# A third sweep of the first SAGE layer begun ahead of the count layer's last sweep, its partial sums set aside in SBUF

**Profiler page.** How to read it: one execution, slowest core, us unless ns; L and a number is a source line. 1 busy time by engine, 2 the same in 40 slices (tenths; PEclk the granted TensorE clock), 3 DMA queues, 4 the chain that set the end, 5 groups by cost and what they waited for, 6 DMA issues and landing times.

```text
span 5244.2 us, 74619 instructions
## 1 busy us (share of the span) xinstructions
PE 4734.3 (90%) x25659; PEld 2544.1 (49%) x25659; DVE 1572.7 (30%) x2983; ACT 1364.7 (26%) x2522; POOL 2487.6 (47%) x1708
## 2 busy tenths in 40 slices
PE   4555555999999999999999799999999999999999
PEld 3555555444444444444555345444444444444444
DVE  9999998100000001100332003113022030220742
ACT  7999999100000111111210002102021020110410
POOL 4888888888888888888888800000000000000100
PEclk7655556999999999999999899999999999999999
DMA  9999998899999999999899886785867858668477
GB/s 343 343 337 341 327 340 224 248 331 293 297 262 295 294 284 306 269 298 288 244 272 262 210 297 195 245 268 168 296 210 228 285 167 284 218 214 286 140 238 249
DMA packets 792328, 1402.59 MB, mean 267 GB/s; under 512 B 268308, under 2 KB 513000, under 8 KB 760808
## 3 DMA queue, kind: packets, MB, share of 16 engines
q1 hardware_dynamic: 552012, 1342.89, 77.3%
q0 software_dynamic: 225792, 0.70, 7.9%
q10 hardware_dynamic: 14364, 56.99, 2.9%
HBM read 1160.09 MB, written 240.26 MB: 267 GB/s over the span
## 4 chain that ended last, share of the span: by engine, by line
PE 42%; POOL 29%; issue 7%; DVE 0%; POOLq 0%; ACT 0%; DMA 0%; ACTq 0%; SPq 0%; DVEq 0%
PE psum L1046 33%; POOL C_adj L603 22%; POOL W_adj L603 7%; PE psum L994 2%; PE psum L996 2%; PE psum L1001 1%; PE psum L998 1%; PE psum L1026 0%; POOLq L597 0%; POOL arena L577 0%; PE psum L974 0%; PE psum L1141 0%; PE psum L1157 0%; PE psum L978 0%; PE psum L1137 0%
## 5 line engine op out<-in xcount | busy, mean ns | idle before, releaser
L1046 PE MATMUL psum<-arena 128*128 128x512 f16 (+3 forms) x14014 | 3668.3, 422 | 43.5 <-DMA arena<-C_adj 30.1
L1046 PEld LDWEIGHTS psum<-arena 128*128 (+2 forms) x14014 | 1669.7, 123 | 1983.4 <-issue 872.0
L603 POOL DMA_INDIRECT W_adj<-arena x784 | 1215.6, 1550 | 279.4 <-issue 241.7
L603 POOL DMA_INDIRECT C_adj<-arena x784 | 1217.5, 1553 | 240.3 <-issue 240.3
L854 POOL TENSOR_TENSOR arena<-arena 128x512 f32 (+1 forms) x13 | 21.6, 1665 | 1693.5 <-DVE arena L1639 1693.5
L477 DVE TENSOR_SCALAR_CACHE_REDUCE arena<-arena 128x2048 bf16<-128x2048 f32 (+5 forms) x294 | 571.9, 2006 | 0.0
L551 PE MATMUL psum<-arena 128*128 (+1 forms) x6664 | 211.3, 166 | 390.0 <-ACT arena L311 322.6
L303 ACT ACTIVATE arena<-arena 128x1280 bf16<-128x1280 f32 (+4 forms) x490 | 426.6, 880 | 40.9 <-ACT arena L311 28.2
L311 ACT ACTIVATE arena<-arena 128x1280 bf16<-128x1280 bf16 (+4 forms) x490 | 424.2, 866 | 0.0
L551 PEld LDWEIGHTS psum<-arena 128*128 128x128 bf16 x6664 | 207.1, 104 | 396.1 <-issue 356.3
L1908 DVE COPY arena<-psum 128x512 f32<-128x512 f32 (+1 forms) x39 | 23.2, 653 | 1002.7 <-PE psum L1103 1002.7
(11 more groups left out here) (278 smaller groups left out, 2476.8 us busy)
## 6 DMA issues: line engine op xcount, KB each, us to landing
arena<-C_adj SPq DMA_DIRECT2D x653, 384.0 KB, 3.8
arena<-C_adj SPq DMA_DIRECT2D x441, 512.0 KB, 4.6
arena<-W_adj SPq DMA_DIRECT2D x196, 1024.0 KB, 5.2
arena<-W_adj SPq DMA_DIRECT2D x163, 768.0 KB, 4.5
arena<-C_adj SPq DMA_DIRECT2D x294, 288.0 KB, 3.7
arena<-W_adj SPq DMA_DIRECT2D x98, 832.0 KB, 5.3
W_adj<-arena SPq DMA_DIRECT2D x24, 3200.0 KB
W_adj<-arena SPq DMA_DIRECT2D x24, 3072.0 KB
```

What stands on the lines that cost most here:

```text
L603: return pool.indirect_dma_start(table, bass.IndirectOffsetOnAxis(idx[:, t:t + 1], 0), values[:, of:of + 1], None, compute_op=ALU.add)
L1046: ins = pe.matmul(psum[:, bank + b, 0:width], lhs, ring[:, slot, offset + b * BANK:offset + b * BANK + width], start=begin and part == 0, ...
```

**Old kernel.**

- time, median of 3 runs: 5249.51 us (5244.81 to 5253.94)
- the profiled execution: its time is the span: 5244.2 us
- TensorE matmul busy: 4734.3 us, 90%
- GpSimd busy: 2487.6 us, 47%
- VectorE busy: 1572.7 us, 30%
- ScalarE busy: 1364.7 us, 26%
- chain that ended last: TensorE, GpSimd: 42%, 29%
- DMA over the span: 1402.59 MB, 267 GB/s

**Computes.**

```python
# layer 0: three GCN convolutions; message sums weighted by edge_weight
h = relu(gcn(x, W1, b1)); h = relu(gcn(h, W2, b2)); x = layernorm(x + gcn(h, W3, b3) @ Wl + bl)
# layer 1: two SAGE convolutions, mean over incoming edges (counts)
def sage(x, Ws, Wn, b):
    summed = segment_sum(x[src], dst); deg = segment_sum(ones, dst)
    return x @ Ws + (summed / maximum(deg, 1)[:, None]) @ Wn + b
x = layernorm(x + sage(relu(sage(x, W1s, W1n, b1)), W2s, W2n, b2))
# layer 2: encoder, 5 GRU steps with segment_sum(m[src], dst), decoder, sigmoid
# layer 3: GCN convolution with counts
...
```

**Patch.** The SAGE sweep over blocks 9 to 12 is begun ahead as well, 41 chunks of it. The early order is now: blocks 9 to 12 in banks 0 to 3, then blocks 2 to 4 in banks 5 to 7, then blocks 5 to 8 in banks 0 to 3. While the second runs, ScalarE and VectorE copy the first one's banks, scaled, to the SBUF tile `aside`, which shares its place with tiles of the later GRU stages. In the SAGE stage the remaining eight chunks of blocks 9 to 12 start new sums, and VectorE scales each bank and adds `aside` to it. All four blocks of that sweep are then read by VectorE, where ScalarE read two.

```diff
-EARLY_LAPS = {"gcn": (4,), "sage": (5, 5)}
+EARLY_LAPS = {"gcn": (4,), "sage": (5, 5, 5)}
+EARLY_TURNS = {"gcn": (0,), "sage": (2, 1, 0)}
+SET_ASIDE = 2
...
+def set_aside(name, arg, sweep):
+    return name == "sage" and sweep == SET_ASIDE
+def on_scalar(name, arg, sweep):
+    n = sweeps_of(name, arg)[sweep][1]
+    return () if set_aside(name, arg, sweep) else range(0, n, 2)
+def on_vector(name, arg, sweep):
+    n = sweeps_of(name, arg)[sweep][1]
+    return range(0, n) if set_aside(name, arg, sweep) else range(1, n, 2)
...
+    gates_at = at[0]
+    aside = take(P, [4, BANK], F32)
+    at[0] = gates_at
     gate_r, gate_z, pre_n, new_n, diff = (take(P, [BANK], F32) for _ in range(5))
...
# sync: order of the early loads
-                    for part, (block, blocks, _) in zip(early_parts(after[0]), sweeps_of(*after)):
+                    for turn in EARLY_TURNS[after[0]]:
+                        part, (block, blocks, _) = early_parts(after[0])[turn], sweeps_of(*after)[turn]
...
# tensor
+                begin = place == 0 or set_aside(*of, sweep) and place == early_parts(of[0])[sweep]
-                chunk(c, slot, sweep, 16 * (lap + 1), place == 0, ahead.features + early_units().index(c // UC) + 1,
+                chunk(c, slot, sweep, 16 * (lap + 1), begin, ahead.features + early_units().index(c // UC) + 1,
                       of=of)
...
-                        for i_, part in enumerate(early_parts("sage")):
-                            if i_:
+                        for i_, turn in enumerate(EARLY_TURNS["sage"]):
+                            part = early_parts("sage")[turn]
+                            if i_ == 1:
                                 pe.wait_ge(s["late_kept"], 1)
                                 pe.wait_ge(s["seconds_read"], ahead.seconds + early_units().index(units[-1]) + 1)
+                            if i_ == 2:
+                                pe.wait_ge(s["aside_kept"], 4)
...
-                                early_spell(place, ahead, ("sage", 0), i_)
+                                early_spell(place, ahead, ("sage", 0), turn)
...
# scalar
+                    if (name, arg) == ("gcn", 2) and sweep == SPLIT:
+                        act.wait_ge(s["consts_set"], 1)
+                        act.wait_ge(s["chunk_used"], base.used - CHUNKS + early_parts("sage")[SET_ASIDE])
+                        for b in (0, 2):
+                            act.activation(aside[:, b, :], psum[:, b, :], ACT.Copy,
+                                           scale=down[:, 0:1]).then_inc(s["aside_kept"], 1)
...
# vector
+                            dve.wait_ge(s["chunk_used"], base.used + early_parts("sage")[SET_ASIDE])
+                            for b in (1, 3):
+                                width = block_width(EARLY_SWEEPS["sage"][SET_ASIDE][0] + b)
+                                dve.tensor_scalar(aside[:, b, 0:width], psum[:, b, 0:width], down[:, 0:1], None,
+                                                  ALU.mult).then_inc(s["aside_kept"], 1)
...
+                        elif set_aside(name, arg, sweep):
+                            ins = dve.scalar_tensor_tensor(out=to[:, c0:c0 + width], in0=psum[:, bank + b, 0:width],
+                                                           scalar=scale, in1=aside[:, b, 0:width], op0=ALU.mult,
+                                                           op1=ALU.add)
```

More of the change, by code:

```diff
@@ L786, in run_layers @@
             "sum_dve sum_act hi_set var_set std_set gates_set pre_set new_set unit_set kept dve_step " \
-            "late_own late_kept dve_stage act_stage abs_set reach_in reach_set probs_in probs_set " \
+            "late_own late_kept aside_kept dve_stage act_stage abs_set reach_in reach_set probs_in probs_set " \
             "enc_in enc_set enc_out enc_kept parts_in " \
@@ L1350, in tensor @@
                 n = sweeps_of(name, arg)[sweep][1]
-                base.sum_dve += n if wide else n // 2
-                base.sum_act += 0 if wide else (n + 1) // 2
+                base.sum_dve += n if wide else len(on_vector(name, arg, sweep))
+                base.sum_act += 0 if wide else len(on_scalar(name, arg, sweep))
                 base.used += CHUNKS
@@ L1553, in scalar @@
                         scale = 1 / LN_SCALE if feeds[1] == "ln" else down[:, feeds[1]:feeds[1] + 1]
-                        for b in range(0, n, 2):
+                        for b in on_scalar(name, arg, sweep):
                             c0, width = (first + b) * BANK, block_width(first + b)
@@ L1904, in vector @@
                         None if feeds[1] is None else down[:, feeds[1]:feeds[1] + 1]
-                    for b in range(0, n) if wide else range(1, n, 2):
+                    if set_aside(name, arg, sweep):
+                        dve.wait_ge(s["aside_kept"], 4)
+                    for b in range(0, n) if wide else on_vector(name, arg, sweep):
                         c0, width = (first + b) * BANK, block_width(first + b)
```

**Predicted.** TensorE was taken to bound the kernel where the change acts, except for one hole. From 5249.5 us, 29.2 for the hole and 2.4 for the clock came off, giving 5218; 2 us allowed made 5220, range 5211 to 5232.

**After the run.** The edit saved 0.75% of the run time.

The changed kernel takes 5212.09 us (median of 4 runs, 5203.01 to 5214.81) against 5250.8 us before (4 runs, 5244.81 to 5253.94): ratio 0.9925, 95% interval 0.9911 to 0.9939. That is 38.7 us less, by the interval 32.0 to 46.7 us.

A forecast was written before the change was run, and what follows sets the result against it.

The forecast's parts named there:

- the hole: TensorE's wait for the count table before the count layer's last sweep: 29.2 us, to be gained by the change.
- The work moved: 41 chunks at 1.42 us, 58.3 us, move from the first SAGE layer to TensorE's early phase, which then ends at 3044.7 us.
- The start of the last sweep: Count layer's last sweep: 96 matmuls took 22.88 us, 20.4 at full rate; with the clock staying up, 2.4 us gained.
- The copies and additions: Set-aside copies and four additions lie beside 50 us of matmuls and cost TensorE nothing.
- The way to a slower time: Early phase: loads fill the queues, the eight-tile ring runs dry, TensorE waits over 35 us: about 5255 us; slower: 0.03.
- The 2 us that the prediction allowed: Early phase: 2 us added to the time because shorter chunks cover the interleaved unit work less well.
- the prediction's two terms: The wait for the count table, 29.2 us, and the last sweep's clock, 2.4 us: 31.6 us gained.

**Why the prediction was right, and which terms were too small.**

**The main cause.** Before the change TensorE ran out of early work at 2984.45 us and stood still for 29.2 us, the hole, until the last counts had landed and the first tile of them was loaded. The change fills that hole with work that had to be done anyway. In the kernel after there is no such wait, and the traced span is 31.3 us shorter. With GpSimd held for 16.1 us ahead of its last batch of counts, the kernel before took 5264.04 us where it takes 5252.34, and the changed kernel 5207.19 us, no more than without the hold: the table's end had set the time, and has left the path.

**The forecast, right with little to spare.** The prediction was 5220 us, with a range from 5211 to 5232; measured were 5212.09 us, 1.1 us above the lower end. The mechanism was the one forecast, but the gain forecast was 29.5 us (from 5249.5) and the one measured 38.7 us (from 5250.8, the median with one run more), so the sum was too small, as the terms below show.

**The work moved, right; one moment misread.** The prediction put 41 chunks at 58.3 us and the start of the last sweep at 3044.7 us. The traced SAGE layer is 57.7 us shorter, and the last sweep starts at about 3042.8 us. The 1.9 us between the two moments are a slip in the reading: the prediction counted the hole back from the sweep's third matmul, at 3015.57 us, to 2986.4 us, but the hole ended with the first, at 3013.69 us. Its length, and so the gain, does not depend on that. With 33 chunks moved in place of 41 the time was 5213.27 us, the same gain; with 17, about 24 us of work and thus less than the hole, it was 5226.86 us, a gain of 25.5 us, and 5.5 us of the wait were back. So once the moved work is longer than the hole, the hole's length counts, and not how much is moved.

**The start of the last sweep, right in kind and too small: 3.9 us in place of 2.4.** The prediction counted only the 96 matmuls that took 22.88 us where full speed makes 20.4, and put the difference down to the clock. Ahead of them TensorE ran two more in 1.03 us, and between them it waited 0.84 us for the second tile. From its first matmul the sweep took 24.76 us before the change and takes about 20.9 us after it: 0.8 us of waiting and 3.0 us of slower matmuls are gone. The windows of the kernel before show the clock (us, busy time and count of TensorE matmul, weight load, VectorE, ScalarE, GpSimd, then clock, DMA share, GB/s):

```profile
3000.00:3010.00 10.00, 0.00 (x0) 0.00 (x0) 0.00 (x0) 0.00 (x0) 8.47 (x6) 0.50 0.22 0
3015.00:3018.00 3.00, 2.43 (x6) 0.89 (x7) 0.00 (x0) 0.00 (x0) 0.00 (x0) 0.50 1.01 325
3021.00:3024.00 3.00, 3.00 (x15) 1.37 (x14) 0.00 (x0) 0.00 (x0) 0.00 (x0) 1.00 1.09 385
```

The granted clock was 0.50 in the hole from 2990 us on and still 0.50 when the sweep began; from 3021 us it was 1.00, and in the kernel after it stays at 1.00 from 2920 to 3060 us. The Trainium skill (TensorE: Matmul & The Clock Gate, Part 1) has an idle array at 1.2 GHz and a busy one at 2.4 GHz. The trace agrees: 0.50 is the lower of the two, in the 29.2 us without a matmul and in the first matmuls behind them, and 1.00 the higher.

**The copies and additions, right.** The prediction took them to cost TensorE nothing. They overlap with matmuls. In the kernel after (line, engine, operation, count: shortest/median/longest ns, first to last start in us), the two copies of ScalarE and two of VectorE to the set-aside tile, and the four additions:

```profile
L1580 ACT ACTIVATE arena<-psum,arena x2: 680/684/687, 2918.7 to 2919.3; 128x512 f32<-128x512 f32 x2
L1934 DVE TENSOR_SCALAR arena<-psum,arena x2: 340/545/750, 2918.7 to 2919.3; 128x512 f32<-128x512 f32 x1, 128x128 f32<-128x128 f32 x1
L1950 DVE SCALAR_TENSOR_TENSOR arena<-psum,arena x4: 340/740/750, 3101.4 to 3103.4; 128x512 f32<-128x512 f32 x3, 128x128 f32<-128x128 f32 x1
```

No wait of TensorE from 2880 to 3200 us names any of them.

**The way to a slower time did not come.** The prediction took a DMA share of 1.02 for full queues, so that the added loads might starve TensorE. In the windows of all engines, 2900 to 2980 us, the kernel before and then the kernel after:

```profile
2900.00:2980.00 80.00, 80.00 (x373) 36.22 (x371) 0.00 (x0) 0.00 (x0) 67.18 (x46) 1.00 0.99 282
```

```profile
2900.00:2980.00 80.00, 80.00 (x393) 37.05 (x391) 1.01 (x2) 1.27 (x2) 67.05 (x46) 1.00 1.03 313
```

The transfers moved 313 GB/s where they had moved 282, TensorE was busy throughout, and GpSimd ran the same 46 instructions, 44 of them indirect writes. The 2 us that the prediction allowed, because the moved chunks are shorter and might cover the small matmuls interleaved with them less well, cannot be seen either: the early work grew by about 58.3 us for 57.7 us taken out of the SAGE layer, and its end alone lay 1.9 us apart in three traces of the kernel before (2982.6 to 2984.5 us).

**The mis-sized term: the hole, 29.2 us.** It was read from one execution and taken off the median of several. That execution was among the quickest of the kernel before: its span was 5244.2 us, and 13 later executions had spans of 5243.5 to 5256.3, median 5250.6. In two more traces of the same kernel the hole was 30.0 and 34.6 us, and in the one with GpSimd held it was 53.7 us, 37.6 without the 16.1 of the hold. The mean of the four is 32.8 us. The last sweep, from its first matmul, took 3.3 to 4.7 us longer than 20.9 us in these four traces, 3.8 on average. Together that makes an estimate of 36.6 us, inside the measured 32.0 to 46.7 us, where the prediction's two terms made 31.6. The 2.1 us between 36.6 and the 38.7 of the medians are within what four runs leave uncertain: the changed kernel's ran from 5203.01 to 5214.81 us, and the profiled one was the slowest of them. Why TensorE's arrival and the table's end vary between executions was not looked into.

**What to carry to other kernels.**

Where an engine waits for a slow producer and other work is moved into the wait, the gain is the shorter of the two, the wait or the moved work: 17 chunks of about 24 us gained 25.5 us by the medians, and 33 and 41 chunks gained the same 39 us. Size the move to the longest wait seen, and don't expect more from moving more. A wait between two chains of work varies from execution to execution, so read it in several traces, or check whether the profiled execution is a quick or a slow one, before it is subtracted from a median. Look also at how the engine starts again behind the wait: here that cost 3.9 us more. To see whether an engine sets the time, hold it up by a known amount and see whether the end moves.

**What was not expected of the hardware.**

A DMA share near 1 did not mean that the transfers could give no more. From 2900 to 2980 us the engines moved 282 GB/s at a share of 0.99 in the kernel before and 313 GB/s at 1.03 in the kernel after, and there 348 GB/s in one window of 20 us at 1.07. At nearly the same share, windows of 20 us moved 263 GB/s (0.99, before) and 311 GB/s (0.98, after). The indirect writes of GpSimd beside them kept their pace, 44 in 80 us in both.
